# Two-layer adaLN transformer on one core: four score products from four row strips, and value strips brought to token order by transposes

## The diff under test

The step `combine` is replaced by `turn0` and, where there are 16 heads, `turn1`, one for each group of eight heads. A turn is four transposes of 128x128 against the identity, which fill a whole bank; VectorE takes the reciprocals of 16 sums and multiplies, once for each turn. In the third attention two heads' exp products and two maxima are issued together (`four_scores`) at the even slot of a pair; a third maximum of a pair, where there is one, goes by itself at the odd slot. The maxima are spread over 14 slots, not 12.

```diff
         def order(c):
-            return (["stat", "xhat"] + (["sq", "hn"] if c.index == 1 else []) + ["ht", "combine", "q", "ot"]
+            return (["stat", "xhat"] + (["sq", "hn"] if c.index == 1 else []) + ["ht"] + ["turn0", "turn1"][0:c.heads // 8]
+                    + ["q", "ot"]
...
+        def early(c):
+            return 3 * c.heads // 4 if c.causal else c.heads - 2
+
         def max_order(c):
             if c.causal:
                 return list(range(c.heads))
-            early, left, found = 3 * c.heads // 4, list(range(c.heads)), []
-            for h in range(early):
-                taken = {h % c.per_group}
-                for _ in range(len([i for i in range(c.heads) if i * early // c.heads == h])):
+            left, found = list(range(c.heads)), []
+            for first in range(0, early(c), 2):
+                taken = {h % c.per_group for h in range(first, first + 2)}
+                for _ in range(len([i for i in range(c.heads) if first <= i * early(c) // c.heads < first + 2])):
...
VectorE:
+                if name in ("turn0", "turn1"):
+                    g = int(name[4])
+                    so_far = strip_groups_until(c, b - 1) + g + 1
+                    dve.wait_ge(turned, so_far)
...
+                    nc.vector.reciprocal(of_group, po[:, :, c.hd]).then_inc(recip_done, 1)
+                    dve.wait_ge(recip_done, so_far)
+                    nc.vector.tensor_tensor(
+                        o_tok[:, r2, :, g * 8 * c.hd:(g + 1) * 8 * c.hd].rearrange("p k (h e) -> p k h e", e=c.hd),
...
TensorE:
-                if name == "combine":
-                    pe.wait_ge(strips_out, strip_groups_until(c, b))
...
-                                last = nc.tensor.matmul(columns[:, k, g, i], o_strips[:, g, at:at + P],
-                                                        strips[:, c.kind, 1:1 + w], start=True, stop=True)
+                if name in ("turn0", "turn1"):
+                    g = int(name[4])
+                    pe.wait_ge(strips_out, strip_groups_until(c, b - 1) + g + 1)
                     for k in range(BLK):
+                        for i in range(2):
+                            to, at = (2 * k + i) * P, i * S + k * P
+                            last = nc.tensor.transpose(bank[:, to:to + P], o_strips[:, g, at:at + P], ident)
+                    last.then_inc(turned, 1)
                 if name == "ot":
-                    pe.wait_ge(o_done, n + 1)
+                    pe.wait_ge(o_done, strip_groups_until(c, b))
...
-            def scores(c, b, r, h, max_heads):
-                for i, _ in max_heads:
-                    max_free(c, b + 1, i)
-                exp_free(c, b, h)
+            def four_scores(c, b, r, h, max_heads):
+                if max_heads:
+                    max_free(c, b + 1, max_heads[-1][0])
+                exp_free(c, b, h + (h > 0))
                 for k in range(BLK):
-                    for i, head in max_heads[0:1]:
+                    for i, head in max_heads:
                         max_scores(c, (r + 1) % RING, i, head, k)
                     exp_scores(c, r, h, k)
-                    for i, head in max_heads[1:]:
-                        max_scores(c, (r + 1) % RING, i, head, k)
+                    exp_scores(c, r, h + 1, k)
+
+            def two_slots(c, b, r, h, table):
+                max_heads = table[h - h % 2][0] + table[h - h % 2 + 1][0]
+                if h % 2 == 0:
+                    four_scores(c, b, r, h, max_heads[0:2])
+                else:
+                    for i, head in max_heads[2:]:
+                        max_free(c, b + 1, i)
+                        for k in range(BLK):
+                            max_scores(c, (r + 1) % RING, i, head, k)
```

More of the change, by code:

```diff
@@ L135, in strip_constants @@
 def strip_constants():
-    out = np.zeros((P, 2, 1 + 4 * 17), np.float32)
+    out = np.zeros((P, 2, 1), np.float32)
     for c in CFGS[0:2]:
@@ L141, in strip_constants @@
             out[j * c.strip + c.krows:j * c.strip + c.krows + 2, c.kind, 0] = -1.0
-        for j in range(4):
-            for d in range(c.hd + 1):
-                out[j * 32 + d, c.kind, 1 + j * (c.hd + 1) + d] = 1.0
     return out
@@ L189, in adaln_two_layers @@
         max_place = sb("max_place", [P, 3, GROUPS, P], F32R)
-        strips = sb("strips", [P, 2, 1 + 4 * 17])
+        strips = sb("strips", [P, 2, 1])
         mod_t = sb("mod_t", [P, 2, 2, NB])
@@ L354, in adaln_two_layers @@
         strips_out = sem("strips_out")
-        combined = sem("combined")
+        turned = sem("turned")
         place_mm = sem("place_mm")
@@ L447, in adaln_two_layers @@
         PREP = ["stat", "xhat", "sq", "hn", "ht", "q", "k", "qd", "v", "sel0", "sel1", "sel2", "sel3"]
-        POST = ["combine", "ot", "y"]
+        POST = ["turn0", "turn1", "ot", "y"]
         MAXIMA = ["rows", "place0", "place1"]
@@ L494, in slots @@
             names = order(c)
-            early = 3 * c.heads // 4
             table = [([], [], []) for _ in range(c.heads)]
@@ L498, in slots @@
                 for i, h in enumerate(max_order(c)):
-                    table[i * early // c.heads][0].append((i, h))
+                    table[i * early(c) // c.heads][0].append((i, h))
             for j, name in enumerate(names):
@@ L1447, in group_out @@
                 act.wait_ge(values_mm, HEADS_BEFORE[c.index] + b * c.heads + 8 * g + 8)
-                at_least(act, combined, n_of(c, b))
+                at_least(act, turned, strip_groups_until(c, b - 1))
                 nc.scalar.copy(o_strips[:, g, :], ps_out[:]).then_inc(strips_out, 1)
@@ L1474, in finish @@
                     post(c, NB - 1, (NB - 1) % RING, name)
-                    if c.index == 1 and name == "combine":
+                    if c.index == 1 and name == "turn1":
                         act_weights(act, RING - 1)
@@ L1749, in post @@
                 pe.wait_ge(*free)
-                if name == "combine":
-                    pe.wait_ge(strips_out, strip_groups_until(c, b))
-                    w = 4 * (c.hd + 1)
-                    columns = bank[:, 0:BLK * c.heads * (c.hd + 1)].rearrange(
-                        "p (k g i c) -> p k g i c", k=BLK, g=c.heads // 8, i=2)
-                    for k in range(BLK):
-                        for g in range(c.heads // 8):
-                            for i in range(2):
-                                at = i * S + k * P
-                                last = nc.tensor.matmul(columns[:, k, g, i], o_strips[:, g, at:at + P],
-                                                        strips[:, c.kind, 1:1 + w], start=True, stop=True)
-                    last.then_inc(combined, 1)
+                if name in ("turn0", "turn1"):
+                    g = int(name[4])
+                    pe.wait_ge(strips_out, strip_groups_until(c, b - 1) + g + 1)
+                    for k in range(BLK):
+                        for i in range(2):
+                            to, at = (2 * k + i) * P, i * S + k * P
+                            last = nc.tensor.transpose(bank[:, to:to + P], o_strips[:, g, at:at + P], ident)
+                    last.then_inc(turned, 1)
                 if name == "ot":
-                    pe.wait_ge(o_done, n + 1)
+                    pe.wait_ge(o_done, strip_groups_until(c, b))
                     for k in range(BLK):
@@ L1789, in max_free @@
             def max_free(c, b, i):
-                if i == 0:
+                if i < 2:
                     pe.wait_ge(sel_out, 4 * n_of(c, b) + 4)
@@ L1908, in _ @@
             readers = {"ht": (ht_out, 1, 1), "q": (q_rope, 1, 1), "k": (k_rope, 1, 1),
-                       "v": (v_out, 1, 1), "combine": (o_done, 1, 1), "ot": (ot_out, 1, 1), "y": (y_out, 1, 1),
+                       "v": (v_out, 1, 1), "ot": (ot_out, 1, 1), "y": (y_out, 1, 1),
                        "rows": (mt_out, 1, 1), "place0": (place_done, 2, 1), "place1": (place_done, 2, 2)}
@@ L1916, in reader_of @@
                     semaphore, count, which = q_lo, 1, 1
+                elif name in ("turn0", "turn1"):
+                    return o_done, strip_groups_until(c, b - 1) + int(name[4]) + 1
                 elif name in ROUTE:
@@ L1967, in segment @@
                                  bank_of(c, "place1"): (place_done, 2 * n + 2)})
-                for h, (max_heads, before, behind) in enumerate(slots(c, *flags(b))):
+                table = slots(c, *flags(b))
+                for h, (max_heads, before, behind) in enumerate(table):
                     if c.causal:
@@ L1973, in segment @@
                     else:
-                        scores(c, b, r, h, max_heads)
+                        two_slots(c, b, r, h, table)
                     walk(c, b, r, *steps, before)
```

17 lines of the change are left out of this document (7 added, 10 removed).

## What the kernel has to compute

```
h = layernorm(x)*(1+ca)+sa;  x = x + ga * attention_0(h)     # 8 heads of 16, causal, window 128, 4 sinks
h = layernorm(x)*(1+cb)+sb;  x = x + gb * block_0(h)         # 16 heads of 8, causal, then 8 experts, 2 per token
h = layernorm(x)*(1+ca)+sa;  x = x + ga * attention_1(h)     # 16 heads of 8, not causal
h = layernorm(x)*(1+cb)+sb;  x = x + gb * experts_1(h)       # 8 experts, 1 per token
```

```
scores = einsum('bhsd,bhtd->bhst', q, k) / scale      # q, k rotated, 16 heads of 8
attn   = softmax(scores)
out    = einsum('bhst,bhtd->bhsd', attn, v)           # then back to tokens x 128, times Wo
```

## Baseline

| | us |
|---|---|
| median of 3 runs | 1937.7 |
| the three runs | 1928.0 to 1939.02 |
| the profiled execution | 1928.09 |
| its span in the trace | 1926.3 |

### Profiler output for the unedited kernel

How to read it: one execution, slowest core, us unless ns; L and a number is a source line. 1 busy time by engine, 2 the same in 40 slices (tenths; PEclk the granted TensorE clock), 3 DMA queues, 4 the chain that set the end, 5 groups by cost and what they waited for, 6 DMA issues and landing times.

```text
span 1926.3 us, 32747 instructions
## 1 busy us (share of the span) xinstructions
PE 1658.2 (86%) x10932; PEld 1191.9 (62%) x10932; DVE 1014.0 (53%) x2470; ACT 711.6 (37%) x1533; POOL 392.4 (20%) x616
## 2 busy tenths in 40 slices
PE   4899999689989899997999996889899898996490
PEld 2677777467666666766888885555555555553360
DVE  2555555354555554547888885555555455442103
ACT  1344444234444444452222222244444344342130
POOL 1222221322222122200000001112122121204306
PEclk7899999698998999998999997688888788765695
DMA  7100000100000000000000002000000000000233
GB/s 244 31 4 4 3 4 8 34 6 4 7 6 6 6 4 1 2 1 1 1 1 0 0 1 61 1 5 6 10 5 9 6 6 8 27 1 24 67 104 91
DMA packets 37285, 38.92 MB, mean 20 GB/s; under 512 B 4560, under 2 KB 30448, under 8 KB 36752
## 3 DMA queue, kind: packets, MB, share of 16 engines
q1 hardware_dynamic: 35088, 32.80, 5.7%
q0 software_dynamic: 2048, 4.20, 0.7%
HBM read 28.53 MB, written 8.45 MB: 19 GB/s over the span
## 4 chain that ended last, share of the span: by engine, by line
PE 73%; DVE 9%; POOL 8%; issue 6%; ACT 2%; DMA 1%; DVEq 0%; SPq 0%; POOLq 0%; ACTq 0%
PE ps_out L1878 12%; PE ps_max L1808 7%; PE ps_four L1027 6%; PE ps_max L1038 6%; PE ps_four L1760 5%; PE ps_four L1834 4%; PE ps_work L1716 4%; PE ps_four L1741 3%; PE ps_work L1721 3%; PE ps_work L1741 3%; DVE row_max L1616 2%; PE ps_max L1798 2%; PE ps_four L1798 2%; PE ps_max L1094 2%; PE ps_four L1085 2%
## 5 line engine op out<-in xcount | busy, mean ns | idle before, releaser
L1459 ACT ACTIVATE attn_f<-ps_four 128x384 f32<-128x384 f32 (+1 forms) x640 | 335.2, 531 | 379.3 <-PE ps_four L1834 374.0
L1616 DVE TENSOR_REDUCE row_max<-ps_max 128x3 f32<-128x384 f32 (+1 forms) x640 | 373.8, 605 | 190.9 <-PE ps_max L1808 186.9
L1808 PE MATMUL ps_max<-k_st,q_st 24*128 24x256 f32 (+2 forms) x1280 | 303.7, 358 | 37.5 <-DVE row_max L1616 24.3
L1878 PE MATMUL ps_out<-attn_f,v_all 128*9 128x256 f32 (+3 forms) x2560 | 325.6, 380 | 0.9 <-ACT attn_f L1449 0.8
L1834 PE MATMUL ps_four<-q_st,k_st 26*128 26x256 f32 (+2 forms) x1280 | 314.3, 332 | 0.0
L1808 PEld LDWEIGHTS ps_max<-k_st,q_st 128*128 128x128 f32 (+1 forms) x1280 | 203.7, 213 | 107.2 <-issue 41.8
L1834 PEld LDWEIGHTS ps_four<-q_st,k_st 128*128 128x128 f32 (+1 forms) x1280 | 216.8, 207 | 13.3 <-issue 4.5
L1878 PEld LDWEIGHTS ps_out<-attn_f,v_all 128*9 128x9 f32 (+1 forms) x2560 | 102.5, 95 | 141.8 <-issue 37.6
L1038 PEld LDWEIGHTS ps_max<-wd,o_both 128*128 128x128 f32 x1024 | 133.9, 192 | 17.5 <-DVE o_both L929 7.1
L1038 PE MATMUL ps_max<-wd,o_both 128*128 128x128 f32 x1024 | 136.0, 276 | 5.0 <-DVE o_both L929 5.0
L1798 PE MATMUL ps_max<-masks,ident_bf 128*128 128x256 bf16 (+1 forms) x384 | 120.1, 313 | 23.0 <-DVE row_max L1616 16.0
(11 more groups left out here) (236 smaller groups left out, 2492.4 us busy)
## 6 DMA issues: line engine op xcount, KB each, us to landing
wd<-in_L_ffn_W SPq DMA_DIRECT2D x16, 256.0 KB, 2.7
gates_all<-in_select SPq DMA_DIRECT2D x3, 1024.0 KB, 6.7
mod<-mod_dram SPq DMA_DIRECT2D x16, 192.0 KB, 3.0
x_all<-in_L_attn_x SPq DMA_DIRECT2D x8, 256.0 KB, 7.1
slots_dram<-attn_f SPq DMA_DIRECT2D x8, 256.0 KB, 5.5
mod<-mod_dram SPq DMA_DIRECT2D x16, 128.0 KB, 2.9
gates_all<-mod_dram SPq DMA_DIRECT2D x2, 1024.0 KB, 9.2
h_tok<-slots_dram SPq DMA_DIRECT2D x8, 256.0 KB, 2.8
```

Of the source, the lines that this page charges most:

```text
L1459: nc.scalar.activation(probs[:, h % 4, 0:w], ps_exp[:, h % 3, 0:w], ACT.Exp, scale=c.scale).then_inc(exp_done, 1)
L1616: nc.vector.tensor_reduce(row_max[:, r2, 0:blocks, h], src, AX_X, ALU.max).then_inc(max_done, 1)
L1808: ins = nc.tensor.matmul(bank[:, at:at + keys.stop], q_st[rows, r, g, k * P:(k + 1) * P], k_st[rows, r, c.k_group(h), keys], start=not c.c ...
L1878: last = nc.tensor.matmul(ps_out[base:base + c.hd + 1, at + first:at + S], v_tok[c.index][:, r, kb, h // (c.heads // c.kv), :], probs[:, h ...
```

## Forecast, written ahead of the run

TensorE's order of work, its remaining waits and the granted clock were taken to set the time. Savings of 44 (third attention), 5 (second) and 1.5 us (first) make 50: 1878 from the profiled execution, 1887 on the median, 1885 taken; range 1850 to 1925.

## On the chip

Change in run time: -5.8%.

| | before | after |
|---|---|---|
| median (lowest to highest), us | 1933.24 (1928.0 to 1939.02), 4 runs | 1823.22 (1817.01 to 1823.91), 4 runs |
| profiled execution, us | 1928.09 | 1822.73 |

The ratio is 0.9423, with a 95% interval of 0.9383 to 0.9463. The forecast was 1885 us in a range of 1850 to 1925: the sign was right, and the gain was 110 us, not 50.

The account below looks back on a forecast made before the run.

Parts of the forecast that it names:

- The low stretch: Third attention, from the idle stretch ahead of `ht`: lower clock for 8 us an entry instead of 11.5, at 0.47 us each.
- Rival 4: Third attention: a short low stretch of 4.5 us, 29.5 us an entry, total 1860 us; chance 0.12.
- The entry without a low stretch: Third attention: an entry wholly at the upper clock takes 28.7 - 2.6 - 0.55 + 1.9 = 27.4 us.
- the walk: Third attention's new slot table stepped through at the upper clock: 27.2 us an entry, 5.1 us of it idle.
- Four strips at the price of one: Third attention's scores: a group of four strips takes 0.43 us, 10 groups an entry instead of 16, saving 2.58 us.
- rival 2: Four strips don't run together: seven groups at 0.86 us, 33.2 us an entry, total 1920 us; chance 0.12.
- The waits: Third attention, TensorE idle at places such as ahead of `ht`, slot 10 (1.0 us) and `rows` (0.9): 1.9 us more an entry.
- Rival 3: Third attention: waits of slots 10 and 13 make the clock fall twice, 36.8 us an entry, total 1977 us; chance 0.08.
- Second attention: Turns save 0.56 us an entry, the group behind `ht` waits 0.3 longer: net -0.25 to -0.35, -5 us in all.
- First attention: Turns take 0.6 us for the combine's 1.05, but `q` waits for ScalarE's copy: 0.1 us an entry, -1.5 us.

Follow-up runs that it names:

- e2: Kernel before with scores in groups of four and maxima over 14 slots, the combine kept in its old slot; 1874.23 us, ratio 0.9714.
- e1: Kernel after with the third attention's scores issued one head at a time over 12 slots, as before (turns alone); 1933.64 us, ratio 0.9972.
- e9: e1 with one step, `rstat` of the third attention, moved from slot 7 to slot 8; 1871.1 us, ratio 0.9694.
- e5: Kernel after with turn0 moved to slot 0 and turn1 directly ahead of `ht`, in the second and third attention; 1772.88 us, ratio 0.917.
- e6: Kernel before with its combine moved directly ahead of `ht` in the second and third attention, nothing else; 1855.85 us, ratio 0.9594.
- e4: Kernel after with the turns as plain matmuls against the identity instead of transposes, in all three attentions; 1834.08 us, ratio 0.9502.
- e8: e5 with its turns as plain matmuls instead of transposes; 1787.66 us, ratio 0.9241.
- e10: e5 with `rstat` of the third attention moved from slot 7 to slot 8; 1771.23 us, ratio 0.9169.
- e3: Kernel after with each group of four scores issued as two pairs, one behind the other; 1826.59 us, ratio 0.9464.

## Afterwards

### Why the prediction was wrong

The missed 60 us are, by stage, 16*(31.2-28.4) = 45 in the third attention and some 9 in the second (11.7 us over 13 entries, 14 over 16, for a forecast of 5); the rest is spread over starts and ends.

**The low stretch (the step that failed).** The prediction took it to last 8 us in every entry, at a price of 0.47 us for each. It lasts 2*0.09*28.4 = 5.1 us in the mean, and it is no constant: of the 13 entries five have 4 to 5 us, four have 9.6 to 11.4 and four have about 2 or less. The price was too high as well: 2.2 us (28.4-26.25) for 5.1 make 0.43, and the entries of 27.72 and 26.25 us, with the same idle time of 4.60, give 0.38. The prediction had taken its price from entries of 35.75 and 32.33 us "with the same work", but they are idle for 3.95 and 3.01 us; their busy time alone gives (31.80-29.32)/(15.0-7.8) = 0.34. So 3.8 us stood in the sum for the low stretch and 2.2 were measured: 1.6 an entry, 26 us in all, 22 of them for its length. Rival 4 (it ends with the turns and the values between them) had the size of five entries and got 0.12.

Why it is shorter is shown in part. With the fours alone it lasts 8.5 us (e2), and the turns bring it to 5.1; with the old scores the turns don't shorten it: 20.0 us in e1 and, with its one long wait shortened, 10.9 in e9, for 11.5 before. The prediction also expected the clock to fall in every entry because of the idle stretch ahead of `ht`. That this stretch bears on the clock is likely from e5 and e6. That it sets off the fall by itself is ruled out: the same waits stand ahead of `ht` in e4 and ahead of 1503.56 in the kernel after with no fall, and e6 is low in 10 of 13 entries without a wait at `ht`. What exactly sets off a fall, and ends it, stays open.

**Every fourth entry.** The prediction used the repeating levels in the earlier trace rows but didn't see their order. They have period four, as `RING` has, and one entry of each four holds the end of the loop, where TensorE waits longer, with "issue" as the releaser. In the kernel before this wait lies in the entry of 35.75 us from which the price was taken:

```profile
1391.57 0.57 PE L1808 MATMUL ps_max<-k_st,q_st 24*128 24x256 f32 x1 [1.73 <-issue]
```

In the second attention the wait is 2.85 us before and 3.73 after. It matters most where falls are rare. In the third attention of e4 and of e8 both falls of the 13 entries stand at it, and in e5 and e10 two of three; in e10 it is the 1.62 us in the entry of 28.65. In the kernel after, most of the 11.4 us of the entry of 31.69 lie at its start, ahead of its end of the loop. So the end of the loop is a likely cause of the falls that e5 has left. That is shown by place only; no run changed the loop.

**The entry without a low stretch**: 27.4 forecast, 27.2 by the walk, 26.25 measured. Busy time falls from 25.51 (e6, with all old work) to 22.66 with the fours (2.85 for 2.58) and to 21.65 with the turns (1.0 for 0.56); idle time is 4.60 us where the walk had 5.1. Each term was a few tenths of a us too careful, and together that is 1.15 us an entry, 18 us. With the 26 of the low stretch this makes 44 of the 45 missed in the third attention. All rivals had the same 27.4 in them, so even rival 4, at 1860, lies 37 us above the result.

**Four strips at the price of one**: right, 0.44 us, so rival 2 falls. The Trainium skill ("TensorE: Matmul & The Clock Gate", Part 3) gives a measured speedup of 3.07 for four row tiles, at 512 columns. Here, at 256 columns, four strips in 0.44 us against one in 0.43 make 3.9, so for these products the measurement decides.

**The waits**: right one by one, to 0.2 us. The one in slot 10 was put at 1.0 and its cause, `rstat` behind GpSimd, was named; that it could be moved, and that twice its length costs 60 us with the old scores (e1, e9), was not seen.

**Rival 3** (two falls an entry, slower) did not come for this kernel: waits of 1.10 and 0.71 us in slots 10 and 13 set off nothing. But the mechanism is real: e1 has it in nine of 13 entries, e9 in five. Both have the old scores; with the fours none of the 13 entries of any run had it.

**Second attention**: the content saved 0.1 us an entry at the upper clock (28.92 to 29.12 us after, for 29.04 to 29.16 before), less than the 0.25 to 0.35 forecast. The 11.7 us come from the clock: by the mean clocks 48 us at the lower level before and 23 after, about 12 us at the prediction's 0.48 for each. The prediction had counted that as noise, three entries either way or 12 us, so this gain is owed to a term that it had put at nothing.

**First attention**: 0.3 us over 11 entries, for 1.1 forecast by 0.1 an entry; `q` waits for ScalarE's copy, as said.

### What to carry to other kernels

Look first at where the granted clock falls within one turn of the loop, at the idle time around that, and at the turns in which it doesn't fall. Moving work that exists anyway into the idle time gave 79 us (e6), more than either part of the change alone (60 for the fours, nothing for the turns, each by itself), and another 50 on top of both (e5). Before taking a price for the lower clock from two entries, check that they are idle for the same time. A change to a list of steps also moves the steps behind it: one that kept its slot while its producers moved half a slot cost 62 us (e1 against e9). A part that gives nothing alone can give its full worth beside another (the turns: 0 in e1, 51 us on top of e2) or once such a wait is gone (e9), so test it in both settings.

### What was not expected of the hardware

- Eight matmuls of four row strips took 0.44 us, and 0.45 when issued as two pairs (e3): neighbours in different strips overlap in both orders of issue.
- A wait of TensorE of 2.1 to 2.2 us in the middle of an entry was followed by a low stretch in nine of 13 entries, in the one shown to the entry's end at 1424.65 (e1). One of 0.75 us at the same place was followed by one in five of 13 (e9), and the waits of 1.10 and 0.71 us in slots 10 and 13 by none (after).
- One us at the lower clock cost 0.34 to 0.43 us in the third attention (before, after), and 0.48 in the second.
- Turns of plain float32 matmuls cost 0.97 us more an entry and came with 0.98 in place of 0.91 of the clock (e4); with the idle stretch filled, both kinds gave 0.925 to 0.927 over the span (e5, e8).
